# The attention bias moved into the context-times-Wo matrix, and a feed-forward bias matmul of 128 rows

## The chip, the cores and the metric

The kernel runs on one core of one Trainium2 chip. The metric is the device time of one execution in microseconds; before the change it is 1881.78 us, the median of 3 runs (1880.83 to 1887.9).

## What is computed

A graph of 3125 nodes with 256 features and 50000 edges, sorted by destination. The input is normalised by rows (`xn`). Three parts follow:

- a graph convolution over `xn` (gather by source, sum by destination, two matrix products with batch norms),
- four layers of a mixer over the same `xn`, each a linear attention and a feed-forward,
- eight experts with top-2 routing over the normalised sum.

The change lies in the mixer. One layer of it is, cut to what matters:

```
h = layernorm(x) * ln1_g + ln1_b
q = softmax((h @ Wq) * s, over a head's 32 features)
k = softmax((h @ Wk) * s, over all 3125 nodes)
context = einsum('bhnd,bhne->bhde', k, h @ Wv)      # 8 heads, 32 x 32 each
x = x + einsum('bhnd,bhde->bhne', q, context) @ Wo + bo
h = layernorm(x) * ln2_g + ln2_b
x = x + gelu(h @ W1 + b1) @ W2 + b2
```

The q of a node sums to 1 in each of its 8 heads. So a row vector `bo / 8`, added to every row of the matrix `context @ Wo`, adds `bo` to every node's output.

## The kernel before

The 3125 nodes are 25 tiles of 125, in 5 groups of 5 tiles. A product in higher precision is made of three float16 matmuls (`mm3`: high by high, high by low, low by high, for each chunk of 128 of the contraction). Weights are scaled by `W_UP` = 64 and split into a high and a low half as they arrive.

Each engine has its own written-out program, and semaphores order them. A layer has two phases. Phase A goes over the five groups and makes k, q and v and gathers the context (`CTXA`). At its end the context is turned, masked to heads, split (`CTX`) and multiplied by Wo (`m_mm`): the result in the PSUM tile `FFP` is scaled by `RKS`, the reciprocal of k's sum, and split into `M`'s high half by ScalarE (line 1090) and into its low half by VectorE (line 1618).

Phase B then runs step by step over the groups. `attention_out` multiplies the q of a group by `M`, five tiles of six matmuls and one bias matmul, alternately in the two banks of `TM`; for the first group it runs ahead of the first step. A step of group g is, in PE's order: `ff1` (eight chunks of 12 matmuls, with six neighbour sums of the graph part, `aggregate`, between them), the transposes of the previous group's first norm, `attention_out` of group g+1, then `ff2`: five tiles of 24 matmuls and one bias matmul, with the transposes of the second norm of group g+1 (`PT<-IDF,QS`) behind the third and the fourth tile. The next step's `ff1` needs that norm. VectorE takes each tile out of `TM` by adding it to the residual `X` (line 1512), makes the statistics (1517, 1522), normalises (1251) and makes the low halves (1258); ScalarE makes the high halves (959, 961). GpSimd computes the norm's scale (`rstd`, lines 365 to 369), in its program order behind 16 of a step's 24 indirect gathers of the graph part (446). The last step of a layer has no attention.

Both biases are added by a matmul as the last of a tile's accumulation:

```
def bias(out, l, w):
    return pe.matmul(out, SEL[:, ds(l, 1), :]..., BIAS[:, w * D:(w + 1) * D], start=False, stop=True)
```

`BIAS` has 8 rows (for each layer the high and the low half of a bias), `SEL` picks the two of layer l. So this matmul contracts over 8 rows, where the others contract over 125 or 128. VectorE prepares `BIAS` at the start (lines 1362 to 1372) in the same stretch in which it prepares the list of edges; a PE matmul (line 572) waits for both.

SP issues the loads: at each layer's start the parameters (line 296), then the first fifth of the feed-forward weights (300) and edge lists (289).

Of the kernel before, what the change touches and what calls it, by code (L numbers as in the profile page):

```python
# [69 lines left out]
def build(nc, a):  # L70
    ctx = ExitStack()
    with ctx:
# [24 lines left out]
        BIAS = sb("BIAS", [2 * L, 2 * D], F16)  # L97
        SEL = sb("SEL", [2 * L, L, TT], F16)
# [21 lines left out]
        M = sb("M", [P, 2, KC, D], F16)  # L120

# [28 lines left out]
        BSF = hid32[:2 * L, 800:800 + 2 * D]  # L150
        BSR = hid32[:2 * L, 1400:1400 + 2 * D]
        BSH = hid32[:2 * L, 2000:2000 + D].bitcast(F16)
# [60 lines left out]
        names = """edge_consts dst_float list_step bn_step x_loaded xn_hl_hi xn_hl_lo xn_stored z_init ctx_scl fac ctx_turned k_sum consts consts0 prm0_loaded prm_loaded wa_loaded wa_used wa_split wb_loaded wb_used wb_split k_mm k_max v_hi q_max qv_mm qv_evac q_exp q_sum q_rinv q_norm q_turned q_hi q_lo ke ke_turned kt_hi kt_lo ctx_zero ctx_mm ctx_acc ctx_lo m_mm m_hi m_lo ao_mm ao_evac f1_mm g_hi g_lo f2_mm f2_evac eps_ready out_stored held dst_loaded cnt cnt_mm g_list list_ready consts1 bias_step oh_loc oh_done agg_mm agg_add gw_loaded zs z_turned zt t_mm t_evac t_stat bn_mv bn_b xhl_loaded xhl_used th_relu th_hi th_lo y_mm y_evac y_stat r_relu r_turned x1 x_in_loaded x_in_used x_plus mw_loaded mw_used mw_split rw_lo x_tok log_mm log rt comb cbg cb_turned ct cb_mm cb_add e1_mm eg_hi eg_lo e2_mm e_out""".split()  # L213
# [28 lines left out]
        def _(sp):  # L242
# [6 lines left out]
            sp.dma_start(BSF, a["bias"]).then_inc(S["prm0_loaded"], 16)  # L249
# [43 lines left out]
            with sp.Fori(0, L) as l:  # L293

                sp.wait_ge(U1.lo, 15 * l + 13)
                sp.dma_start(PRM[:, :], a["prm"][ds(l, 1)].rearrange("a p c -> p (a c)"))\
                    .then_inc(S["prm_loaded"], 16)
                def load_wb(l, g):
                    sp.wait_ge(S["wb_used"], l * NG + g + 1)
                    sp.dma_start(STB[:, :], a["wb"][ds(l, 1), :, ds(g, 1), :].rearrange("b p a c -> p (b a c)"))\  # L300
                        .then_inc(S["wb_loaded"], 16)

                load_wb(l, 0)
                edges_of(l * NG, range(EXTRA, RING))
# [12 lines left out]
                edges_of(l * NG + NG, range(EXTRA))  # L317
# [38 lines left out]
        def _(pool):  # L356
# [18 lines left out]
            pool.memset(SELF, W_UP).then_inc(S["consts0"], 1)  # L375
            pool.iota(KIDI[:, :], pattern=[[P, 2]], base=0, channel_multiplier=1).then_inc(S["consts0"], 1)
# [3 lines left out]
            pool.wait_ge(S["consts0"], 8)  # L380
# [14 lines left out]
            pool.wait_ge(S["consts0"], 11)  # L395
# [3 lines left out]
            pool.tensor_copy(SEL[:, :, :], SELF).then_inc(S["consts"], 1)  # L399
# [53 lines left out]
            with pool.Fori(0, L) as l:  # L453
# [76 lines left out]
        def _(pe):  # L530
# [49 lines left out]
            def bias(out, l, w):  # L580

                return pe.matmul(out, SEL[:, ds(l, 1), :].rearrange("p a c -> p (a c)"), BIAS[:, w * D:(w + 1) * D],  # L582
                                 start=False, stop=True)
# [32 lines left out]
            def attention_out(l, g, n, first, second):  # L616

                for j in range(TG):
                    if j == 0:
                        pe.wait_ge(*first)  # L620
                        pe.wait_ge(S["q_lo"], 3 * n + 4)
                    if j == 1:
                        pe.wait_ge(*second)
                    if j > 1:
                        pe.wait_ge(S["ao_evac"], n * TG + j)
                    mm3(TM[:TT, j % 2, :D], lambda x, k: ft(x, k, g * GT + j * TT, TT),
                        lambda y, k: M[:, y, k, :], KC, more=True)
                    bias(TM[:TT, j % 2, :D], l, 0).then_inc(S["ao_mm"], 1)
# [314 lines left out]
        def _(act):  # L943
# [135 lines left out]
            with act.Fori(0, L) as l:  # L1079
# [147 lines left out]
        def _(v):  # L1227
# [134 lines left out]
            v.tensor_scalar(BSF[:, 0:D], BSF[:, 0:D], W_UP, None, ALU.mult).then_inc(S["bias_step"], 1)  # L1362
            v.tensor_reduce(EVEN[:, 0:1], IDF[:2 * L, 0:2 * L].rearrange("p (l w) -> p w l", w=2)[:, 0, :], AX, ALU.add).then_inc(S["bias_step"], 1)
            v.tensor_reduce(EVEN[:, 1:2], IDF[:2 * L, 0:2 * L].rearrange("p (l w) -> p w l", w=2)[:, 1, :], AX, ALU.add).then_inc(S["bias_step"], 1)
            v.wait_ge(S["bias_step"], 3)
            v.tensor_copy(BSH, BSF).then_inc(S["bias_step"], 1)
            v.wait_ge(S["bias_step"], 4)
            v.tensor_tensor(BSR, BSF, BSH, ALU.subtract).then_inc(S["bias_step"], 1)
            v.wait_ge(S["bias_step"], 5)
            v.tensor_scalar(BSR, BSR, EVEN[:, 1:2], None, ALU.mult).then_inc(S["bias_step"], 1)  # L1370
            v.wait_ge(S["bias_step"], 6)
            v.scalar_tensor_tensor(BIAS[:, :], BSH, EVEN[:, 0:1], BSR, ALU.mult, ALU.add).then_inc(S["g_list"], 1)
# [222 lines left out]
            with v.Fori(0, L) as l:  # L1595
# [325 lines left out]
```

## Time and profile before

| | |
|---|---|
| time, median of 3 runs | 1881.78 us |
| profiled execution: span, first to last instruction | 1871.9 us |
| mean granted TensorE clock | 0.946 |
| PE busy | 1590.1 us (85%), 11687 matmuls |
| VectorE (DVE) busy | 1228.2 us (66%) |
| ScalarE (ACT) busy | 971.9 us (52%) |
| GpSimd (POOL) busy | 749.6 us (40%) |
| chain that ended last, by engine | PE 56%, DVE 12%, issue 9%, ACT 8%, POOL 6%, DMA 5% |

The profile comes from one execution, for which the page gives the span alone; the runs' times include what lies around it. PE is the matmul engine and PEld its weight loads, which run beside it. "Idle before" is the time that an engine stood still ahead of a group of instructions, with the engine and line that ended it; "issue" is idle time for which nothing is seen that was waited for. A matmul's end is modelled, and the next one starts before it, so periods are read from start to start.

### The profile page before, as it was taken

How to read it: one execution, taken by the hardware profiler on the slowest of the kernel's cores; microseconds unless marked ns; L12 is line 12 of the kernel's file. 1: busy time of each engine (PE TensorE's matmuls, PEld its weight loads, DVE VectorE, ACT ScalarE, POOL GpSimd, SP SyncE). 2: the span in 40 equal slices, each digit the busy share in tenths (PEclk: the TensorE clock that was granted, in tenths of full speed). 3: DMA queues.
4: the chain of work that ended last, by engine and by line, in shares of the span. 5: the costliest groups of instructions: out<-in, count | busy, mean ns of one | idle time of the engine just before them, and what ended most of it. 6: DMA issues, size and time to landing. Idle time of an engine off the chain costs nothing.

```text
span 1871.9 us, 41467 instructions
## 1 busy us (share of the span) xinstructions
PE 1590.1 (85%) x11687; PEld 1258.2 (67%) x11687; DVE 1228.2 (66%) x3619; ACT 971.9 (52%) x2287; POOL 749.6 (40%) x894
## 2 busy tenths in 40 slices
PE   0278799988889998869999896999897868999998
PEld 0156588876668886647888664888775656787776
DVE  4779676758866775976776595777544585555554
ACT  3765455556445564645555454456535734454443
POOL 3243666642466662356665334666432040000000
PEclk9999899999989999989999996999988957999999
DMA  3121222220122221012222102267631220000000
GB/s 99 47 61 31 75 82 81 78 56 19 37 80 81 80 78 39 28 46 82 78 78 67 34 27 59 74 81 76 62 63 60 69 73 1 14 0 14 14 14 15
DMA packets 65651, 100.62 MB, mean 54 GB/s; under 512 B 27620, under 2 KB 46578, under 8 KB 65530
## 3 DMA queue, kind: packets, MB, share of 16 engines
q0 software_dynamic: 23424, 63.99, 15.2%
q1 hardware_dynamic: 42106, 35.17, 6.4%
q8 instruction: 57, 0.93, 0.2%
q14 instruction: 64, 0.52, 0.1%
HBM read 92.72 MB, written 6.40 MB: 53 GB/s over the span
## 4 chain that ended last, share of the span: by engine, by line
PE 56%; DVE 12%; issue 9%; ACT 8%; POOL 6%; DMA 5%; DVEq 1%; ACTq 0%; SPq 0%; POOLq 0%
PE TM L560 24%; PE FFP L560 20%; PE TM L637 4%; POOL KV L446 3%; ACT FT L959 2%; DMA QS<-in_x 2%; PE TM L582 2%; PE PT L711 2%; ACT PT L961 2%; PE PT L552 2%; DMA X<-in_x 2%; POOL RS L367 1%; DVE H L1251 1%; ACT HID L1023 1%; DVE HID L1418 1%
## 5 line engine op out<-in xcount | busy, mean ns | idle before, releaser
L446 POOL DMA_INDIRECT KV<-xn_hl,IDXR x488 | 468.0, 959 | 247.1 <-issue 160.2
L560 PE MATMUL FFP<-FT,WBs 128*128 (+2 forms) x1920 | 286.1, 301 | 16.4 <-DVE FT L1258 10.6
L560 PE MATMUL TM<-WBs,HID 128*125 128x256 f16 x2400 | 286.4, 277 | 7.4 <-DVE X L1512 7.4
L560 PEld LDWEIGHTS TM<-WBs,HID 128*125 128x125 f16 x2400 | 265.7, 138 | 17.0 <-issue 10.1
L959 ACT ACTIVATE FT<-PT,PRM 128x250 f32 (+3 forms) x240 | 132.0, 550 | 244.9 <-PE PT L552 244.9
L560 PEld LDWEIGHTS FFP<-FT,WBs 128*128 128x128 f16 x1920 | 187.1, 99 | 95.9 <-DVE FT L1258 11.4
L1072 ACT ACTIVATE HID<-FFP,PRM 128x375 f16<-128x375 f32 x320 | 168.2, 526 | 138.1 <-PE FFP L560 138.0
L1532 DVE TENSOR_TENSOR HID<-FFP,HID 128x375 f16<-128x375 f32 x320 | 145.7, 478 | 57.8 <-ACT FFP L1074 57.3
L1204 ACT ACTIVATE HID<-FFP,EB 128x375 f16<-128x375 f32 (+1 forms) x160 | 83.7, 523 | 146.1 <-PE FFP L560 146.1
L1074 ACT ACTIVATE FFP<-FFP,PRM 128x375 f32<-128x375 f32 x320 | 159.5, 498 | 0.0
L560 PE MATMUL TM<-KV,HID 128*125 128x256 f16 (+1 forms) x1200 | 153.0, 275 | 5.9 <-DVE X L1836 3.7
L1512 DVE SCALAR_TENSOR_TENSOR X<-TM,X 125x256 f32 (+1 forms) x200 | 84.1, 421 | 112.3 <-PE TM L582 107.9
L560 PE MATMUL TM<-WAs,FT 128*125 128x512 f16 x600 | 145.1, 383 | 14.4 <-DVE QS L1463 13.9
L461 POOL TENSOR_TENSOR QN<-QS,RINV 125x256 f32<-125x256 f32 x100 | 59.0, 615 | 215.1 <-DVE RINV L1475 215.1
L560 PEld LDWEIGHTS TM<-KV,HID 128*125 128x125 f16 x1200 | 131.4, 136 | 19.5 <-DVE X L1814 12.0
L560 PE MATMUL FFP<-FT,KV 128*128 (+2 forms) x960 | 144.0, 300 | 0.3 <-issue 0.3
L1258 DVE TENSOR_TENSOR FT<-PT,FT 128x500 f32 (+1 forms) x132 | 77.5, 588 | 87.5 <-ACT PT L961 87.2
L1814 DVE SCALAR_TENSOR_TENSOR X<-TM,Z,X 125x256 f32 (+1 forms) x200 | 92.6, 477 | 58.8 <-PE TM L560 58.4
L637 PE MATMUL TM<-KV,OH 128*125 128x256 f16 x976 | 127.3, 274 | 2.2 <-DMA KV<-xn_hl,IDXR 1.2
L961 ACT ACTIVATE PT<-PT,PRM 128x250 f32<-128x250 f32 (+1 forms) x240 | 126.1, 525 | 0.0
L552 PE MATMUL PT<-IDF,H 125*128 125x125 f32 x290 | 52.1, 321 | 81.9 <-DVE FT L1258 42.8
L560 PEld LDWEIGHTS FFP<-FT,KV 128*128 128x128 f16 (+1 forms) x960 | 93.6, 99 | 39.7 <-issue 6.0
(224 smaller groups left out, 2773.3 us busy)
## 6 DMA issues: line engine op xcount, KB each, us to landing
STB<-in_wb SPq DMA_DIRECT2D x20, 410.0 KB, 3.3
KV<-xn_hl,IDXR POOLq DMA_INDIRECT x488, 2.8
STA<-in_wa SPq DMA_DIRECT2D x25, 205.0 KB, 3.0
WBs<-in_mw SPq DMA_DIRECT2D x5, 819.5 KB, 4.2
X<-in_x SPq DMA_DIRECT2D x5, 625.0 KB
xn_hl<-KV SPq DMA_DIRECT2D x5, 625.0 KB
QS<-in_x SPq DMA_DIRECT2D x5, 625.0 KB
out<-X SPq DMA_DIRECT2D x5, 625.0 KB
```

Of the source, the lines that this page charges most:

```text
L446: pool.indirect_dma_start(out=GAT[:, r, c, :], out_offset=None, in_=a["xn_hl"], in_offset=bass.IndirectOffsetOnAxis(ap=IDXR[:, r, 2 * c:2 ...
L552: last = pe.transpose(PT[:, i % 2, c * 250 + t * TT:c * 250 + (t + 1) * TT], H[:, 2 * i + t, c * P:(c + 1) * P], IDF[:TT, :TT])
L560: last = pe.matmul(out, lhs(x, k), rhs(y, k), start=(k == 0 and s == 0), stop=(not more and k == chunks - 1 and s == len(PASSES) - 1))
L637: last = pe.matmul(TM[:TT, u % 2, :D], OH[:, u, c, :], GAT[:, u, c, s * D:(s + 1) * D], start=(c == 0 and s == 0), stop=(c == EC - 1 and s ...
L959: act.activation(ft(0, c, g * GT + off, w), ps, ACT.Identity, bias=bias[:, c:c + 1], scale=scale[:, c:c + 1]).then_inc(U.hi, 1)
L961: act.activation(ps, ps, ACT.Identity, bias=bias[:, c:c + 1], scale=scale[:, c:c + 1]).then_inc(U.hi, 1)
L1072: act.activation(HID[:, 0, m, off:off + w], ps, ACT.Gelu, bias=PRM[:, 8 + m:9 + m], scale=1 / W_UP).then_inc(S["g_hi"], 1)
L1074: act.activation(ps, ps, ACT.Gelu, bias=PRM[:, 8 + m:9 + m], scale=1 / W_UP).then_inc(S["g_hi"], 1)
L1204: act.activation(HID[:, 0, 2 * q + m, off:off + w], ps, ACT.Gelu, bias=EB1[:, ds(e * KC + m, 1)], scale=1 / W_UP).then_inc(S["eg_hi"], 1)
L1512: v.scalar_tensor_tensor(x, TM[:TT, j % 2, :D], scale, x, ALU.mult, ALU.add).then_inc(evac, 1)
L1532: v.tensor_tensor(HID[:, 1, m, off:off + w], FFP[:, 2 * (m % 2) + p, :w], HID[:, 0, m, off:off + w], ALU.subtract).then_inc(S["g_lo"], 1)
L1814: v.scalar_tensor_tensor(xt_, TM[:TT, j % 2, :D], CB[:, :, :].rearrange("p t e -> p (t e)")[:, ds(g * (TG * E) + e + j * E, 1)], xt_, ALU. ...
```

## The change

The attention bias leaves `attention_out`. SP loads the layer's `bo` into all 128 rows of `BO`, GpSimd scales it once per layer by `W_UP / HEADS`, and VectorE adds it while it takes the matrix out of PSUM (`MS`); ScalarE then makes the high half of `M` from `MS`, and VectorE the low half. The feed-forward bias stays a matmul, but `SEL` and `BIAS` now have 128 rows, all but 8 of them zero. `BIAS` loses the attention half of its columns, and the step that scaled them.

```
-        BIAS = sb("BIAS", [2 * L, 2 * D], F16)
-        SEL = sb("SEL", [2 * L, L, TT], F16)
+        BIAS = sb("BIAS", [P, D], F16)
+        SEL = sb("SEL", [P, L, TT], F16)
...
+        BO = KV[:, 6144:6144 + D]
+        MS = KV[:, 6400:6400 + KC * D].rearrange("p (c n) -> p c n", c=KC)
...
-            sp.dma_start(BSF, a["bias"]).then_inc(S["prm0_loaded"], 16)
+            sp.dma_start(BSF, a["bias"][:, D:2 * D]).then_inc(S["prm0_loaded"], 16)
...
+                sp.dma_start(BO, a["bias"][ds(l * 2, 1), 0:D].broadcast_to([P, D])).then_inc(S["bo_loaded"], 16)
...
+            pool.memset(SEL[:, :, :], 0.0).then_inc(S["consts0"], 1)
+            pool.memset(BIAS[:, :], 0.0).then_inc(S["consts0"], 1)
...
+                hold(pool, S["bo_loaded"], 16 * l + 16)
+                pool.tensor_scalar(BO, BO, W_UP / HEADS, 0.0, ALU.mult, ALU.add).then_inc(S["bo_up"], 1)
...
-            def bias(out, l, w):
-                return pe.matmul(out, SEL[:, ds(l, 1), :].rearrange("p a c -> p (a c)"), BIAS[:, w * D:(w + 1) * D],
+            def bias(out, l):
+                return pe.matmul(out, SEL[:, ds(l, 1), :].rearrange("p a c -> p (a c)"), BIAS[:, :],
                                  start=False, stop=True)
...
-                        lambda y, k: M[:, y, k, :], KC, more=True)
-                    bias(TM[:TT, j % 2, :D], l, 0).then_inc(S["ao_mm"], 1)
+                        lambda y, k: M[:, y, k, :], KC).then_inc(S["ao_mm"], 1)
...
-                act.wait_ge(S["m_lo"], 3 * l + 1)
-                hold(act, S["m_mm"], l + 1)
                 for m in range(KC):
-                    act.activation(M[:, 0, m, :], FFP[:, 0, m * D:(m + 1) * D], ACT.Copy, scale=RKS[:, m:m + 1])\
-                        .then_inc(S["m_hi"], 1)
+                    act.wait_ge(S["m_sum"], KC * l + m + 1)
+                    act.activation(M[:, 0, m, :], MS[:, m, :], ACT.Copy).then_inc(S["m_hi"], 1)
...
-            v.tensor_scalar(BSF[:, 0:D], BSF[:, 0:D], W_UP, None, ALU.mult).then_inc(S["bias_step"], 1)
...
+                v.wait_ge(S["m_lo"], 3 * l + 1)
+                v.wait_ge(S["bo_up"], l + 1)
+                v.wait_ge(S["m_mm"], l + 1)
                 for m in range(KC):
-                    v.wait_ge(S["m_hi"], KC * l + KC)
-                    v.scalar_tensor_tensor(M[:, 1, m, :], FFP[:, 0, m * D:(m + 1) * D], RKS[:, m:m + 1],
-                                           M[:, 0, m, :], ALU.mult, ALU.subtract).then_inc(S["m_lo"], 1)
+                    v.scalar_tensor_tensor(MS[:, m, :], FFP[:, 0, m * D:(m + 1) * D], RKS[:, m:m + 1],
+                                           BO, ALU.mult, ALU.add).then_inc(S["m_sum"], 1)
+                for m in range(KC):
+                    v.wait_ge(S["m_hi"], KC * l + m + 1)
+                    v.tensor_tensor(M[:, 1, m, :], MS[:, m, :], M[:, 0, m, :], ALU.subtract).then_inc(S["m_lo"], 1)
```

## Rows read from the trace of the kernel before

**Rows 1.** The page's chain that ended last, shares of the span by line.

```profile
PE TM L560 24%; PE FFP L560 20%; PE TM L637 4%; POOL KV L446 3%; ACT FT L959 2%; DMA QS<-in_x 2%; PE TM L582 2%; PE PT L711 2%; ACT PT L961 2%; PE PT L552 2%; DMA X<-in_x 2%; POOL RS L367 1%; DVE H L1251 1%; ACT HID L1023 1%; DVE HID L1418 1%
```

**Rows 2.** The tile BIAS: its weight loads, and what they waited for.

```profile
L582 PEld LDWEIGHTS TM<-BIAS,SEL x200: 127/128/178, 194.2 to 1374.6; 8*125 x100
...
  issue: 36.9, 200
```

**Rows 3.** Timeline of PE in one step (start us, us, operation, [idle before]).

```profile
314.82 0.82 PE L560 MATMUL TM<-M,FT 128*125 128x256 f16 x6
...
320.78 2.83 PE L560 MATMUL TM<-WBs,HID 128*125 128x256 f16 x24 [0.34 <-DVE X L1512]
...
323.54 0.32 PE L582 MATMUL TM<-BIAS,SEL 8*125 8x256 f16 x1
...
323.79 2.83 PE L560 MATMUL TM<-WBs,HID 128*125 128x256 f16 x24
...
329.81 1.07 PE L552 MATMUL PT<-IDF,QS 125*128 125x125 f32 x8
...
330.72 2.79 PE L560 MATMUL TM<-WBs,HID 128*125 128x256 f16 x24
...
337.19 3.37 PE L560 MATMUL FFP<-FT,WBs 128*128 x24 [0.20 <-DVE FT L1258]
```

**Rows 4.** Timeline of DVE in the same step.

```profile
317.42 0.67 DVE L1258 TENSOR_TENSOR FT<-PT,FT 128x500 f32 x1
...
320.22 0.42 DVE L1512 SCALAR_TENSOR_TENSOR X<-TM,X 125x256 f32 x1 [0.24 <-PE TM L582]
...
327.02 1.77 DVE L1251 TENSOR_SCALAR QS<-X,RS,MR 125x256 f32 x5 [2.58 <-POOL MR L369]
...
329.65 0.41 DVE L1512 SCALAR_TENSOR_TENSOR X<-TM,X 125x256 f32 x1
...
334.47 0.68 DVE L1258 TENSOR_TENSOR FT<-PT,FT 128x500 f32 x1 [1.11 <-ACT PT L961]
...
336.65 0.40 DVE L1258 TENSOR_TENSOR FT<-PT,FT 128x250 f32 x1
```

**Rows 5.** Timeline of ACT in the same step.

```profile
316.48 0.57 ACT L961 ACTIVATE PT<-PT,PRM 128x250 f32<-128x250 f32 x1
```

**Rows 6.** Timeline of PE: an attention tile at a layer's start, fourth layer.

```profile
1145.74 1.54 PE L560 MATMUL TM<-M,FT 128*125 128x256 f16 x6
```

**Rows 7.** One window of the fourth layer's first attention, PE busy (count), granted clock.

```profile
1144.00:1153.00 9.00, 9.00 (x35) 0.50 0.31 91
```

**Rows 8.** Timeline of POOL: the first second-norm scale of each of the four layers.

```profile
202.34 0.20 POOL L365 TENSOR_SCALAR VE<-MV 125x5 f32<-125x5 f32 x1 [2.56 <-DVE MV L1522]
...
518.89 0.20 POOL L365 TENSOR_SCALAR VE<-MV 125x5 f32<-125x5 f32 x1 [1.76 <-DVE MV L1522]
...
834.32 0.20 POOL L365 TENSOR_SCALAR VE<-MV 125x5 f32<-125x5 f32 x1
...
1155.19 0.20 POOL L365 TENSOR_SCALAR VE<-MV 125x5 f32<-125x5 f32 x1 [4.98 <-DVE MV L1522]
```

**Rows 9.** Timelines of ACT and DVE: M made in the first layer.

```profile
190.95 0.84 ACT L1090 ACTIVATE M<-FFP,RKS 128x256 f16<-128x256 f32 x2 [0.36 <-PE FFP L750]
...
191.82 0.88 DVE L1618 SCALAR_TENSOR_TENSOR M<-FFP,RKS,M 128x256 f16<-128x256 f32 x2 [0.78 <-ACT M L1090]
```

**Rows 10.** Timeline of SP: the parameter load of the second layer.

```profile
404.35 0.34 SPq L296 DMA_DIRECT2D PRM<-in_prm  x1
```

**Rows 11.** The page's costliest groups: POOL's normalisation of q.

```profile
L461 POOL TENSOR_TENSOR QN<-QS,RINV 125x256 f32<-125x256 f32 x100 | 59.0, 615 | 215.1 <-DVE RINV L1475 215.1
```

**Rows 12.** Timelines of DVE and PE: the bias table and what waits for it.

```profile
72.90 0.74 DVE L1372 SCALAR_TENSOR_TENSOR BIAS<-HID 8x512 f16<-8x512 f16 x1
...
73.70 2.08 PE L572 MATMUL TM<-KV,HID 128*128 128x512 f32 x2 [9.30 <-DVE BIAS L1372]
```

**Rows 13.** Timeline of PE: a feed-forward tile late in the fourth layer.

```profile
1327.41 4.50 PE L560 MATMUL TM<-WBs,HID 128*125 128x256 f16 x24 [1.01 <-DVE X L1512]
```

More of the change, by code:

```diff
@@ L149, in build @@
         SELF = hid32[:2 * L, 200:200 + L * TT].rearrange("p (l c) -> p l c", l=L)
-        BSF = hid32[:2 * L, 800:800 + 2 * D]
-        BSR = hid32[:2 * L, 1400:1400 + 2 * D]
-        BSH = hid32[:2 * L, 2000:2000 + D].bitcast(F16)
+        BSF = hid32[:2 * L, 800:800 + D]
+        BSR = hid32[:2 * L, 1400:1400 + D]
+        BSH = hid32[:2 * L, 2000:2000 + D // 2].bitcast(F16)
         EVEN = hid32[:2 * L, 2300:2302]
@@ L211, in build @@
         UX, U1, U2, U3 = Unit("x"), Unit("1"), Unit("2"), Unit("3")
[L213 removed]
+        names = """edge_consts dst_float list_step bn_step x_loaded xn_hl_hi xn_hl_lo xn_stored z_init ctx_scl fac ctx_turned k_sum consts consts0 prm0_loaded prm_loaded wa_loaded wa_used wa_split wb_loaded wb_used wb_split k_mm k_max v_hi q_max qv_mm qv_evac q_exp q_sum q_rinv q_norm q_turned q_hi q_lo ke ke_turned kt_hi kt_lo ctx_zero ctx_mm ctx_acc ctx_lo bo_loaded bo_up m_mm m_sum m_hi m_lo ao_mm ao_evac f1_mm g_hi g_lo f2_mm f2_evac eps_ready out_stored held dst_loaded cnt cnt_mm g_list list_ready consts1 bias_step oh_loc oh_done agg_mm agg_add gw_loaded zs z_turned zt t_mm t_evac t_stat bn_mv bn_b xhl_loaded xhl_used th_relu th_hi th_lo y_mm y_evac y_stat r_relu r_turned x1 x_in_loaded x_in_used x_plus mw_loaded mw_used mw_split rw_lo x_tok log_mm log rt comb cbg cb_turned ct cb_mm cb_add e1_mm eg_hi eg_lo e2_mm e_out""".split()
         S = {n: sem(n) for n in names}
@@ L379, in _ @@
             pool.iota(EDGI, pattern=[[TT, NT + 1]], base=0, channel_multiplier=0).then_inc(S["consts0"], 1)
-            pool.wait_ge(S["consts0"], 8)
+            pool.wait_ge(S["consts0"], 10)
             pool.tensor_copy(EDGF, EDGI).then_inc(S["edge_consts"], 1)
@@ L394, in _ @@
                                pattern=[[-2, L], [0, TT]], channel_multiplier=1).then_inc(S["consts0"], 1)
-            pool.wait_ge(S["consts0"], 11)
+            pool.wait_ge(S["consts0"], 13)
             pool.affine_select(out=SELF, in_=SELF, compare_op=ALU.is_ge, fill=0.0, base=1,
@@ L398, in _ @@
             hold(pool, S["consts1"], 1)
-            pool.tensor_copy(SEL[:, :, :], SELF).then_inc(S["consts"], 1)
+            pool.tensor_copy(SEL[:2 * L, :, :], SELF).then_inc(S["consts"], 1)
             pool.affine_select(out=heads, in_=heads, compare_op=ALU.is_ge, fill=0.0, base=DH - 1,
@@ L665, in ff2 @@
                     lambda y, k: WBs[:, y, W20 + k * D:W20 + (k + 1) * D], FC, more=True)
-                bias(TM[:TT, j % 2, :D], l, 1).then_inc(S["f2_mm"], 1)
+                bias(TM[:TT, j % 2, :D], l).then_inc(S["f2_mm"], 1)
             def step(l, g, n, free, before, after):
@@ L1361, in _ @@
             v.wait_ge(S["prm0_loaded"], 48)
-            v.tensor_scalar(BSF[:, 0:D], BSF[:, 0:D], W_UP, None, ALU.mult).then_inc(S["bias_step"], 1)
             v.tensor_reduce(EVEN[:, 0:1], IDF[:2 * L, 0:2 * L].rearrange("p (l w) -> p w l", w=2)[:, 0, :], AX, ALU.add).then_inc(S["bias_step"], 1)
             v.tensor_reduce(EVEN[:, 1:2], IDF[:2 * L, 0:2 * L].rearrange("p (l w) -> p w l", w=2)[:, 1, :], AX, ALU.add).then_inc(S["bias_step"], 1)
+            v.wait_ge(S["bias_step"], 2)
+            v.tensor_copy(BSH, BSF).then_inc(S["bias_step"], 1)
             v.wait_ge(S["bias_step"], 3)
-            v.tensor_copy(BSH, BSF).then_inc(S["bias_step"], 1)
+            v.tensor_tensor(BSR, BSF, BSH, ALU.subtract).then_inc(S["bias_step"], 1)
             v.wait_ge(S["bias_step"], 4)
-            v.tensor_tensor(BSR, BSF, BSH, ALU.subtract).then_inc(S["bias_step"], 1)
+            v.tensor_scalar(BSR, BSR, EVEN[:, 1:2], None, ALU.mult).then_inc(S["bias_step"], 1)
             v.wait_ge(S["bias_step"], 5)
-            v.tensor_scalar(BSR, BSR, EVEN[:, 1:2], None, ALU.mult).then_inc(S["bias_step"], 1)
-            v.wait_ge(S["bias_step"], 6)
-            v.scalar_tensor_tensor(BIAS[:, :], BSH, EVEN[:, 0:1], BSR, ALU.mult, ALU.add).then_inc(S["g_list"], 1)
+            v.scalar_tensor_tensor(BIAS[:2 * L, :], BSH, EVEN[:, 0:1], BSR, ALU.mult, ALU.add).then_inc(S["g_list"], 1)
             v.wait_ge(S["cnt_mm"], 2)
```

## The prediction

> **What bounds the kernel now.** I read the chain that ended last first, then the tile BIAS, then one step's timelines engine by engine. The chain lies mostly on TensorE [rows 1]: the feed-forward and attention products of line 560, and 2% on line 582, the bias matmuls themselves. So the reader should first see that a matmul taken out of PE's stream can count, and then ask where it does not.
>
> The 200 bias matmuls have 8 rows. Their weight load is as short as any (128 ns), but PE stands 36.9 us in all ahead of them, 0.185 us each, for nothing that the profile names [rows 2]. The step that starts at 295.5 shows the price [rows 3]. A feed-forward tile of 24 matmuls that follows transposes takes 2.79 us; less the last one's 0.27, that is 23 intervals of 0.11. The bias ends the tile at 320.78 with 23 intervals and starts at 323.54: the group's last matmul begins near 323.34, so 0.20 pass into the bias, and 0.25 pass until the next tile at 323.79. Inside a stream both would be 0.11. The eight transposes at 329.81, of 125 rows, and the 128-row tile behind them (330.72) stand 0.91 apart, 0.11 each: between 125 and 128 rows there is no such gap. I take the few rows to be its cause.
>
> PE does not set the end everywhere. In the same step it waits 0.34 us for DVE's last residual before the feed-forward's second product (320.78), and 0.20 for the layer norm's low part before the next step (337.19) [rows 3]; and the norm cannot start before POOL, behind its gathers, has the scales (327.02) [rows 4].
>
> **The change, part by part.** *Feed-forward bias, 100 times, 128 rows.* A tile period is 3.01 us (320.78 to 323.79). As a 25th ordinary matmul it is 25 x 0.109 = 2.735: 0.275 saved. Bounds from the rows: nothing, if the gap belongs to the place and not to the rows, and 0.34 (0.45 less one interval), if it cost nothing at all. I take 0.275.
>
> The Trainium skill speaks against this part: "TensorE: Matmul & The Clock Gate", section "LDWEIGHTS (loading the stationary operand)", has the load's time set by columns alone, so that a load of few rows takes as long as a full one. The trace agrees on the duration (128 ns), not on the 0.185 us ahead of it. By that rule this part would be worth 0.
>
> *Attention bias, 100 matmuls gone.* On PE each frees 0.45 - 0.11 = 0.34 us; the question is who is next. In the model step DVE takes the first two tiles, then the previous norm's low part (317.42), then tiles three to five with statistics between them, in order [rows 4]. That low part now starts behind the second residual, but it also needs ACT's fourth pass, which ends at 316.48 + 0.57 = 317.05 [rows 5]; with the usual 0.19 behind ACT (my estimate) it can move from 317.42 to 317.24, by 0.18, no more. Behind it DVE runs without a gap except the 0.24 it waits for the last bias (320.22). So the last residual comes 0.18 + 0.24 = 0.42 earlier, not 5 x 0.34 = 1.7.
>
> *One step together.* The next norm's transposes (329.81) come 0.42 + 3 x 0.275 = 1.25 earlier, at 328.56. Four normalised tiles have to be there: 327.02 + 3 x 0.34 + 0.41 = 328.45. POOL sets that, and it leaves 0.1 us. From there the order is transposes, ACT, low parts (334.47, 336.65), next step: 7.38 us (329.81 to 337.19), which keep their length. The other two feed-forward tiles save 0.55 on PE that is not needed: the fourth now waits for DVE's second output tile (329.65 + 0.41 + 0.14 = 330.2, with the 0.14 that lie between 320.22 + 0.42 and 320.78; PE is ready at 329.47), and ends in time for the low part, not before it. So 1.25 a step. Four steps of each layer have both parts: 16 x 1.25 = 20.0. A layer's last step has only the feed-forward: 4 x 5 x 0.275 = 5.5.
>
> *The first attention of a layer.* It runs partly at the lower of TensorE's two levels: six matmuls take 1.54 us [rows 6] at a granted clock of 0.50, 1.2 GHz [rows 7], and 0.82 at 2.4 GHz [rows 3], so a bias is worth up to 0.34 x 1.54/0.82 = 0.6, five 3.0 (estimate). Then POOL makes the scales; what it waits there for DVE is all that can be won: 2.56, 1.76, nothing, 4.98 [rows 8]. I take 1.7 (five at 0.34, the layer whose last tiles are at the higher level), 1.7, 0 and 3.0: 6.4.
>
> *M.* Before, two ACT passes (0.84) and then two DVE passes (0.88) stand one behind the other [rows 9]. After, DVE makes two sums, ACT copies each as it comes, DVE subtracts: six passes instead of four, but three deep and two at a time. Two sums 0.88 with the first ACT pass under the second, the second ACT pass 0.42 behind, one subtraction 0.42 behind that: 1.72, as before. The hand-overs may add 0.3 a layer, or take as much: 0, bounds -1.2 to +1.2 over four layers. What is queued behind the waits is ACT's second norm and DVE's first residual; both need M anyway.
>
> *The bias row.* One more DMA per layer on SP behind the parameter load, whose issue is 0.34 us [rows 10], ahead of a weight load and four edge lists, and one POOL pass of 128 x 256 in the first phase, where a pass of that size is 0.615 us and POOL stands idle 215 us over the kernel [rows 11]. Both are needed some 70 us later: 0; uncovered, 1.0 a layer.
>
> *The start.* The bias table is half as wide and one DVE pass shorter; PE waits for it, 9.3 us [rows 12]. Its last pass is 0.74 for 512 columns; with four such passes halved in part I take 1.0, between 0 and 1.7. Two memsets on POOL come before the first input has landed: 0.
>
> Sum: 20.0 + 5.5 + 6.4 + 1.0 = 32.9 off the profiled span of 1871.9, 1839.0. The runs lie 9.9 above the span in the median (1881.78), which I keep: **1849 us**, 1.7% faster. Its own range, with the bounds above and 0.3 either way on a step, is 1838 to 1860.
>
> **The rivals.** *The few rows don't matter* (the gap comes from the place at a tile's end, and a load of 128 rows pays it too): the feed-forward bias keeps its 0.45. Left are 16 x 0.42 + 6.4 + 1.0 = 14.1: 1868. The 0.185 us ahead of every 8-row load and none at 125 rows speak against it.
>
> *PE bounds the steps after all:* DVE, ACT and POOL follow, as their waits have room. Then a step wins 5 x 0.34 + 5 x 0.275 = 3.1: 49.2 + 5.5 + 6.4 + 1.0 = 62, 1820. For it speaks the chain's share on PE; against it the two waits of 0.34 and 0.20 and the scales at 327.02.
>
> *The clock falls:* with PE now waiting ahead of the fourth feed-forward tile and ahead of the next step, TensorE is granted the lower level there. A tile late in the fourth layer shows it: 1.01 us of waiting ahead of it, and 4.50 instead of 2.79 [rows 13], 1.71 lost. 32 such places would cost 55 against 33 won: 1904. It decides from 20 places on. Against it: the waits would be 0.7 at most, and the present 0.34 and 0.20 leave the tiles behind them at 2.83.
>
> *The change doesn't act:* the time goes into other waits, 1876 to 1881. The 0.185 us ahead of each of the 200 loads, on the engine that holds most of the chain, speak against it.
>
> **How the numbers follow.** Forecast 0.69, few rows don't matter 0.12, PE bounds all 0.10, clock 0.04, no effect 0.05. The range of 8 in 10 holds the forecast's and the first rival's, and reaches part of the way to the second: 1826 to 1869. A measurement of this kernel can tell about 0.5%, 9.4 us, from no change. Faster by more: the first three, 0.91; within: 0.05; slower: 0.04.
>
> **What would show it.** On PE: no idle ahead of the feed-forward bias's load, tiles 2.73 to 2.79 apart; an attention tile at 0.66 and waits on DVE's line 1512 between tiles. Transposes 1.2 to 1.3 earlier within a step, and steps near 40.5 us; if they stay at 41.7, POOL's scales or DVE's order took all. PE's share of waiting ahead of a step rises from 0.2. Wrong would be a 0.2 us gap still ahead of a 128-row load, or 2 us and more between M's product and the first attention tile.

## The result, and the profile after

The changed kernel takes 1856.57 us in the median of 4 runs (1855.06 to 1861.38); the kernel before took 1882.05 beside it (4 runs, 1880.83 to 1887.9). The ratio is 0.9849, with a 95% interval of 0.9819 to 0.9879: 25.5 us faster. Forecast were 32.9 us and a time of 1849, in a range of 1826 to 1869. The direction and the main cause hold; 7 us of the gain are missing, and the parts of the sum came out otherwise than forecast. The span of the profiled execution is 1854.6 (granted clock 0.944), its own time 1856.39.

The page's chain that ended last, shares of the span by engine and by line (to be set against [rows 1]):

```profile
PE 45%; POOL 13%; DVE 13%; issue 11%; DMA 8%; ACT 7%; DVEq 1%; SPq 1%; POOLq 0%; ACTq 0%
PE TM L567 19%; PE FFP L567 18%; POOL KV L451 8%; PE TM L643 3%; DMA QS<-in_x 2%; POOL RS L370 2%; PE PT L717 2%; ACT PT L967 2%; DMA X<-in_x 2%; ACT FT L965 2%; DMA QN<-xn_hl 1%; ACT HID L1029 1%; DVE QS L1255 1%; DVE H L1255 1%; DVE ST L1520 1%
```

The bias line has left the chain, PE's share of it has sunk from 56% to 45%, and POOL's has risen from 6% to 13%, most of it its gathers (KV, line 451; 3% before). That is the first sign of where the missing part went.

Now the bias matmul itself, as before in [rows 2]. The tile BIAS of the kernel after (line, engine, tile, count, min/median/max ns, first and last start, shape):

```profile
L589 PEld LDWEIGHTS TM<-BIAS,SEL x100: 136/137/138, 236.3 to 1347.1; 128*125 x100
L589 PE MATMUL TM<-BIAS,SEL x100: 272/273/273, 236.4 to 1347.2; 128*125 128x256 f16 x100
```

The line "issue: 36.9, 200" of [rows 2] has no successor: nothing stands ahead of the loads any more. The load lasts longer than before (137 against 128 ns), and yet the tile is shorter. PE in the third step of the first layer, which begins at 289.37 (start us, us, operation, [idle before]; to be set against [rows 3]):

```profile
312.64 0.86 PE L567 MATMUL TM<-M,FT 128*125 128x256 f16 x6 [0.51 <-DVE X L1515]
...
314.27 2.83 PE L567 MATMUL TM<-WBs,HID 128*125 128x256 f16 x24 [0.55 <-DVE X L1515]
316.93 0.27 PE L589 MATMUL TM<-BIAS,SEL 128*125 128x256 f16 x1
317.04 2.78 PE L567 MATMUL TM<-WBs,HID 128*125 128x256 f16 x24
319.66 0.27 PE L589 MATMUL TM<-BIAS,SEL 128*125 128x256 f16 x1
319.77 2.78 PE L567 MATMUL TM<-WBs,HID 128*125 128x256 f16 x24
...
322.50 1.02 PE L559 MATMUL PT<-IDF,QS 125*128 125x125 f32 x8
324.49 2.83 PE L567 MATMUL TM<-WBs,HID 128*125 128x256 f16 x24 [0.97 <-DVE X L1515]
...
330.10 0.27 PE L589 MATMUL TM<-BIAS,SEL 128*125 128x256 f16 x1
330.21 3.37 PE L567 MATMUL FFP<-FT,WBs 128*128 x24
```

Three things are to be seen. The tile period (317.04 to 319.77) is 2.73, where it was 3.01: bias and next tile follow at 0.11 each. The transposes start 33.13 us into the step (322.50 - 289.37), where they stood at 34.35 (329.81 - 295.46): 1.22 earlier, and 1.25 were forecast. But the step is shorter by 0.89 only (330.21 - 289.37 = 40.84 against 41.73): behind the transposes PE waits 0.97 for VectorE's second output tile, and the next step's first product (330.21) now stands directly behind the fifth bias, where it had waited for the norm's low part.

The steps of the first two layers, from start to start of `ff1` on PE's timeline, in us:

| | step 1 | step 2 | step 3 | step 4 |
|---|---|---|---|---|
| before, layer 1 | 41.90 | 41.91 | 41.73 | 41.67 |
| after, layer 1 | 40.15 | 40.29 | 40.84 | 40.71 |
| before, layer 2 | 42.24 | 41.97 | 41.71 | 41.68 |
| after, layer 2 | 40.47 | 40.48 | 40.78 | 41.75 |

The second steps of the four layers win 1.62, 1.49, 1.71 and 1.48, more than the 1.25; the third ones 0.89, 0.93, -0.17 and 0.32, the fourth ones 0.96, -0.07, 0.84 and -1.36. All 16 steps together win 13.7 of the 20.0 forecast.

What sets the third and fourth steps stands on POOL's timeline. Before, in the step that begins at 337.19 (start us, us, operation, [idle before]):

```profile
340.58 0.20 POOL L369 TENSOR_TENSOR MR<-MV,RS 125x5 f32<-125x5 f32 x1
...
341.51 1.06 POOL L417 TENSOR_TENSOR WAs<-STA,WAs 128x410 f32 x1 [0.22 <-POOL STA L415]
346.96 1.06 POOL L446 DMA_INDIRECT KV<-xn_hl,IDXR  x1 [4.38 <-PE TM L637]
```

After, in the same place:

```profile
321.16 0.20 POOL L372 TENSOR_TENSOR MR<-MV,RS 125x5 f32<-125x5 f32 x1
...
332.41 0.20 POOL L368 TENSOR_SCALAR VE<-MV 125x5 f32<-125x5 f32 x1 [0.54 <-DVE MV L1525]
...
333.97 0.20 POOL L372 TENSOR_TENSOR MR<-MV,RS 125x5 f32<-125x5 f32 x1
...
334.90 1.06 POOL L422 TENSOR_TENSOR WAs<-STA,WAs 128x410 f32 x1 [0.22 <-POOL STA L420]
340.34 1.06 POOL L451 DMA_INDIRECT KV<-xn_hl,IDXR  x1 [4.38 <-PE TM L643]
...
360.35 0.20 POOL L368 TENSOR_SCALAR VE<-MV 125x5 f32<-125x5 f32 x1
...
361.90 0.20 POOL L372 TENSOR_TENSOR MR<-MV,RS 125x5 f32<-125x5 f32 x1
```

And SP (SPq is the sequencer that issues the loads) between 325 and 350, after:

```profile
336.37 0.34 SPq L313 DMA_DIRECT2D STA<-in_wa  x1
337.70 10.46 SPq L291 DMA_DIRECT2D IDXR<-in_edges  x6
```

Read together, these rows form a loop. POOL splits the staged k, q and v weights (334.90, ends at 335.96). Only then may SP load the next ones into the same buffer (336.37), and the edge lists are issued behind that load (337.70). The first gather, which needs a list, runs at 340.34, 2.64 behind that issue and 4.38 behind the split. The profile puts the wait down to PE's `TM L643`, which frees buffers; that the list decides is tested below. Sixteen gathers follow, 1.25 us apart, and behind the last one the next second-norm scales (VE at 360.35, without a wait, MR at 361.90). VectorE normalises from these, makes one-hots and the second output tile; PE waits for that tile, makes the last two feed-forward tiles; VectorE takes their moments; POOL the first-norm scales (332.41 after a wait of 0.54); and then splits again. From MR at 321.16 to MR at 361.90 the loop takes 40.74, and that is the step. Before, the step was 41.7, POOL waited 1.55 us there for the moments, and the fourth feed-forward tile followed the transposes without a wait (330.72 [rows 3]), so the loop was open at that place.

The second steps are not yet held by the loop: at the start of those of the first three layers POOL waits 1.38 to 1.61 us for the moments, and 0.54 to 0.56 in the steps behind them (nothing in two of them, of which more below).

The fourth step of the fourth layer is a case of its own: it takes 45.57 before and 46.93 after. POOL's first gather waits 7.39 us there before and 10.52 after, where some 4.4 are usual, and in the kernel after the profile names the list itself:

```profile
1278.42 1.07 POOL L451 DMA_INDIRECT KV<-xn_hl,IDXR  x1 [10.52 <-DMA IDXR<-in_edges]
```

Why the lists are slow there, in both kernels, is not shown. Without this step the other 15 win 15.0 of 18.75 forecast.

### The profile page after: what moved, and what is told of

Its sections match the earlier page's. It is cut to its first block, busy times and chain, and to the rows that moved or that the text cites. A ratio compares the mean times of both kernels' runs of the same rounds, so it can differ in the third digit from the quotient of the medians.

```text
span 1854.6 us, 41308 instructions
## 1 busy us (share of the span) xinstructions
PE 1535.4 (83%) x11587; PEld 1249.1 (67%) x11587; DVE 1227.2 (66%) x3626; ACT 972.2 (52%) x2287; POOL 753.4 (41%) x900
## 4 chain that ended last, share of the span: by engine, by line
PE 45%; POOL 13%; DVE 13%; issue 11%; DMA 8%; ACT 7%; DVEq 1%; SPq 1%; POOLq 0%; ACTq 0%
PE TM L567 19%; PE FFP L567 18%; POOL KV L451 8%; PE TM L643 3%; DMA QS<-in_x 2%; POOL RS L370 2%; PE PT L717 2%; ACT PT L967 2%; DMA X<-in_x 2%; ACT FT L965 2%; DMA QN<-xn_hl 1%; ACT HID L1029 1%; DVE QS L1255 1%; DVE H L1255 1%; DVE ST L1520 1%
## 5 line engine op out<-in xcount | busy, mean ns | idle before, releaser
L567 PE MATMUL TM<-WBs,HID 128*125 128x256 f16 x2400 | 278.5, 274 | 20.1 <-DVE X L1515 20.1
L567 PEld LDWEIGHTS TM<-WBs,HID 128*125 128x125 f16 x2400 | 264.6, 137 | 26.6 <-issue 13.7
L643 PE MATMUL TM<-KV,OH 128*125 128x256 f16 x976 | 128.1, 275 | 4.1 <-DMA KV<-xn_hl,IDXR 2.9
```

What stands on the lines that cost most here:

```text
L567: last = pe.matmul(out, lhs(x, k), rhs(y, k), start=(k == 0 and s == 0), stop=(not more and k == chunks - 1 and s == len(PASSES) - 1))
L643: last = pe.matmul(TM[:TT, u % 2, :D], OH[:, u, c, :], GAT[:, u, c, s * D:(s + 1) * D], start=(c == 0 and s == 0), stop=(c == EC - 1 and s ...
```

## The experiments

All times are medians; "before" was run on the same chips, beside the first four kernels with 1882.51 (23 runs), beside the next four with 1880.61 (11), beside the last three with 1878.03 (11).

**The two halves alone.** The attention part, with the feed-forward bias left at 8 rows:

```diff
-  return pe.matmul(out, SEL[:, ds(l, 1), :]..., BIAS[:, :],
+  return pe.matmul(out, SEL[:2 * L, ds(l, 1), :]..., BIAS[:2 * L, :],
```

> The attention half of the change alone: bo is added into M, the feed-forward bias keeps a matmul of 8 rows. Theory A (the parts add up as in the prediction's sum: 16 x 0.42 in the steps, and some 10 us at the layers' first attentions, as the trace of the changed kernel shows): 17 us under the kernel before, 1865. Theory B (a ring through POOL, SP and the edge lists holds a middle step at about 40.8 us, whoever saves): the first attentions' 10 us and up to 0.5 a step, 1863 to 1866; the halves then add up to more than the whole change.

Measured: 1872.18 (ratio 0.993, 0.9904 to 0.9956), second and third steps 41.1 to 41.6. And the kernel before with both bias matmuls over 128 rows:

```diff
-  BIAS = sb("BIAS", [2 * L, 2 * D], F16)
-  SEL = sb("SEL", [2 * L, L, TT], F16)
+  BIAS = sb("BIAS", [P, 2 * D], F16)
+  SEL = sb("SEL", [P, L, TT], F16)
...
+  pool.memset(SEL[:, :, :], 0.0)
+  pool.memset(BIAS[:, :], 0.0)
...
```

> The other half alone: both biases stay matmuls, both with 128 rows (all but 8 of them zero). No gap ahead of their weight loads is expected in the trace. Theory A: 16 x (3 x 0.275 + 0.1) + 5.5 + about 5 at the first attentions = 25 us, then with the other half's 17 the whole would have given 42, not 25.5. Theory B: middle steps come down from 41.7 to 40.8 to 41 us and not below, 12 + 5.5 + 5 = 22 us under before, 1859.

Measured: 1858.33 (ratio 0.987, 0.9827 to 0.9912), second steps 40.2 to 40.5 and third steps 40.8 (41.6 in the third layer), which are those of the whole change. So 128 rows in both bias matmuls bring 24.2 us, the attention part alone 10.3, and the whole change 25.5, not 34.5. The two are not exact halves: the second kernel widens the attention's bias matmuls too, so that part of the attention's gain is in both. The feed-forward's rows with an attention bias of 8 rows were not run; beside the attention part they are worth the 15.6 us from 1872.18 to 1856.57, where 13.2 + 5.5 = 18.7 were forecast. The gap belongs to the rows and not to the place at a tile's end: the rival that gave the feed-forward part nothing falls. That something else holds the steps is not shown by these sums; the next edit tests it.

**The edge lists out of the loop.** On SP, the lists of the next step ahead of the load that waits for POOL's split:

```diff
 with sp.Fori(0, NG - 1) as g:
-    next_wa(l, g)
     edges_of(l * NG + g + 1)
+    next_wa(l, g)
```

In the whole change:

> The changed kernel, and on SP the next group's six edge lists are issued ahead of the next weight load instead of behind it, so that they no longer wait for POOL's weight split (about 3.4 us of the ring). Theory B: the first gather of a step starts at about 6 us instead of 9.8 to 10.2, the scales stand some 3.5 us earlier, middle steps fall from 40.8 to about 40.3, PE's idle in the third chunk (0.6) shrinks: 6 to 10 us under the changed kernel, 1847 to 1851. Theory C (the steps are held by PE and by the order of DVE's work alone): the scales come earlier but nothing moves, 1855 to 1858.

and in the kernel before:

> The same reordering on SP in the kernel before, as the control. In the kernel before the scales stand at 31.5 us in a step and the transposes that need them at 34.4, so theories B and C both expect no change beyond 3 us: 1879 to 1884. If it gains 6 us and more, the ring already held the kernel before.

Measured: after, 1847.32 (0.9808, 0.9762 to 0.9853), third steps 39.94 to 40.06; before, 1881.63 (0.9985, 0.9948 to 1.0022), second to fourth steps unchanged at 41.6 to 42.1. The same edit is worth nothing before and some 9 us after, by the medians (7.7 by the ratios, whose intervals overlap; the slowest of its six runs, 1853.62, lies under the fastest of the whole change, 1855.06). POOL in the reordered kernel after:

```profile
331.15 0.20 POOL L368 TENSOR_SCALAR VE<-MV 125x5 f32<-125x5 f32 x1 [2.38 <-DVE MV L1525]
...
333.65 1.06 POOL L422 TENSOR_TENSOR WAs<-STA,WAs 128x410 f32 x1 [0.22 <-POOL STA L420]
336.55 1.06 POOL L451 DMA_INDIRECT KV<-xn_hl,IDXR  x1 [1.83 <-PE TM L643]
```

SP there:

```profile
333.93 13.00 SPq L291 DMA_DIRECT2D IDXR<-in_edges  x6
347.27 0.33 SPq L313 DMA_DIRECT2D STA<-in_wa  x1
```

and PE at the end of its third step:

```profile
323.03 2.79 PE L567 MATMUL TM<-WBs,HID 128*125 128x256 f16 x24
...
329.51 1.67 PE L567 MATMUL FFP<-FT,WBs 128*128 x11 [0.62 <-DVE FT L1262]
```

The first gather again stands 2.62 behind the issue of the list (336.55 - 333.93), though only 1.83 behind the split instead of 4.38: it is the list that it waits for; POOL has 2.38 us to spare at the moments instead of 0.54; the wait of 0.97 ahead of the fourth feed-forward tile is gone (323.03), and what is late ahead of the next step is the norm's low part again, as the forecast had it. With the loop cut, third and fourth steps win 1.55 to 1.8 each against before in the first three layers.

**TensorE's work taken away in the loop's presence.** The feed-forward's bias matmul left out:

```diff
-      lambda y, k: WBs[:, y, W20 + k * D:W20 + (k + 1) * D], FC, more=True)
-  bias(TM[:TT, j % 2, :D], l).then_inc(S["f2_mm"], 1)
+      lambda y, k: WBs[:, y, W20 + k * D:W20 + (k + 1) * D], FC).then_inc(S["f2_mm"], 1)
```

> The whole change without any bias matmul in the feed-forward (the feed-forward's second bias is left out of what is computed): 100 matmuls of 0.109 us less on TensorE. Ring theory: only the last two tiles of a step lie in the loop, so a middle step wins 0.1 to 0.2 us; the layers' last steps win up to 0.55 each; together 3 to 5 us, 1851 to 1854, middle steps 40.6 to 40.8. Rival, TensorE's own work binds the steps: 0.55 a step, 20 steps, 11 us, 1845, middle steps 40.2 to 40.3.

Measured: 1857.72 (1853.84 to 1860.76), no faster at all. The third step of the first layer is 40.62, by 0.22 shorter, as the two tiles of 0.11 that lie in the loop would have it, but those of the second and third layers are shorter by 0.09 and 0.04 only; the fourth feed-forward tile there waits 1.01 for VectorE. The rival with 11 us falls, and the loop theory's 3 to 5 are not seen in the time either; the runs' granted clocks are 0.939 to 0.942, under the 0.944 to 0.950 of the whole change, so a gain of that size could be hidden.

**Another link of the loop.** On VectorE the second output tile ahead of the fourth one-hot:

```diff
   if after:
       normalise(U2, n + 1, g + 1, H2)
-      one_hot(n + 1, 3)
   out(1)
   st1(0)
+  if after:
+      one_hot(n + 1, 3)
```

> The whole change, and DVE makes the feed-forward's second output tile and its statistics ahead of the fourth one-hot of the next step instead of behind it. Ring theory (middle steps are bound by the loop norm scales, second output tile, last feed-forward tiles, second moments, POOL's split, SP's next load, edge lists, 16 gathers, norm scales): the fourth feed-forward tile no longer waits so long, the loop is 0.4 to 0.6 us shorter, middle steps 40.2 to 40.4 instead of 40.8; 8 to 12 such steps, so 3 to 6 us less than with the whole change alone, 1851 to 1854. Rival, TensorE's own work and the norm bind the steps: the second tile is on neither, steps stay at 40.8 and the time at 1856 to 1857, or the later one-hot costs something.

Measured: 1855.53 (1849.73 to 1861.91), which is no change. The third step of the first layer went from 40.84 to 40.37, as forecast, that of the second from 40.78 to 40.73 only, and the fourth steps of the first three layers won 0.05 to 0.2. VectorE's work up to the norm's low part is the same in sum, and PE now waits 0.46 for that low part ahead of the last two transposes in the step. So the link is there, and cutting it exposes another wait beside it; the first and last steps of the layers were longer in the profiled execution (40.6 to 41.4, 37.9 to 40.5), so that its total doesn't tell what the link is worth. Both reorderings together:

> The whole change with both reorderings: on SP the next step's edge lists ahead of the wait for the next weights, and on DVE the second output tile ahead of the fourth one-hot. Ring theory: with the edge lists out of the loop the middle steps (39.95 to 40.1 with the first reordering alone) are bound by TensorE and the norm, so that the second reordering adds nothing or up to 0.3 us a step: 1842 to 1848. Rival, the loop through the second output tile still binds: 0.4 to 0.6 a step more, 1838 to 1842.

Measured: 1847.8 (0.9809, 0.9772 to 0.9845), third steps 39.95 to 40.21. This is the time of the lists' reordering alone; once the lists are out, the second output tile sets nothing.

**What the attention part is worth beside the rows.** The kernel before with 128 rows in both bias matmuls, and the lists first:

> Before, with both bias matmuls over 128 rows (the bias stays a matmul in each attention tile) and on SP the next step's edge lists ahead of the wait for the next weights. With the whole change and the same reordering the middle steps were 39.95 to 40.1 us and the time 1847. If only the loop through SP and POOL had hidden the worth of the removed attention matmul, it shows here: steps 40.3 to 40.5, time 1850 to 1854. If the rows alone bring all that the steps can take (the norm's scales come from POOL at the same time either way), steps are 39.95 to 40.1 here too and the time is 1846 to 1850.

Measured: 1843.78 (0.9826, 0.9789 to 0.9863), third steps 39.99 to 40.30. Without moving the attention bias at all the steps are as short. The five bias matmuls of 0.11 that it keeps in a step cost nothing that can be measured. The intervals of this kernel and of the other two with the lists first overlap; which of the three is the best can't be told. Their medians lie 9 to 13 us under that of the whole change; by the ratios to the kernel before, which was run beside each, it is 4 to 8 us.

**What the gap is.** The feed-forward's bias over 64 of the 128 rows:

```diff
-  return pe.matmul(out, SEL[:, ds(l, 1), :]..., BIAS[:, :],
+  return pe.matmul(out, SEL[:64, ds(l, 1), :]..., BIAS[:64, :],
```

> The whole change with the feed-forward's bias matmul over 64 rows instead of 128 (only the first rows are not zero, so the sum is the same). If the gap of 0.09 us ahead of a bias matmul and 0.14 us behind it belongs to any change between a full and a smaller number of rows, it comes back: tile period 3.01 us, middle steps 41.1 to 41.4, time 1872 as with the attention part alone. If it belongs to few rows (32 or fewer) only, the tile period stays at 2.73 and the time at 1856.

Measured: 1874.03 (one run). PE in a feed-forward product:

```profile
279.05 2.83 PE L567 MATMUL TM<-WBs,HID 128*125 128x256 f16 x24
281.82 0.32 PE L589 MATMUL TM<-BIAS,SEL 64*125 64x256 f16 x1
282.07 2.83 PE L567 MATMUL TM<-WBs,HID 128*125 128x256 f16 x24
```

The period is 3.02, and 17.5 us of idle time stand again ahead of the 100 loads: half the rows pay as 8 do. The same with 96 rows:

> The whole change with the feed-forward's bias matmul over 96 rows (the rest stays: its neighbours have 128). With 64 rows the bias stood 203 ns behind the tile's last matmul and the next tile 250 ns behind it, with 128 rows 109 and 109, and transposes of 125 rows stand at 109 too. Theory one, the gap comes at 64 rows and below: 109 and 109, tile period 2.73, time 1855 to 1860. Theory two, it comes with fewer than some number between 96 and 125 rows: 203 and 250, tile period 3.01, time near 1874.

Measured: 1855.27 (one run), the time of the whole change, and on PE:

```profile
279.58 2.78 PE L567 MATMUL TM<-WBs,HID 128*125 128x256 f16 x24
282.20 0.27 PE L589 MATMUL TM<-BIAS,SEL 96*125 96x256 f16 x1
282.31 1.02 PE L559 MATMUL PT<-IDF,QS 125*128 125x125 f32 x8
```

0.11 behind the bias, and 2.73 for the tile: no gap. The limit lies between 64 and 96 rows. Last, in the kernel with the attention part alone, two bias matmuls of 8 rows in a row, so that the bias is added twice:

```diff
+  pe.matmul(out, SEL[:2 * L, ds(l, 1), :]..., BIAS[:2 * L, :], start=False, stop=False)
   return pe.matmul(out, SEL[:2 * L, ds(l, 1), :]..., BIAS[:2 * L, :],
```

> The attention part alone (feed-forward bias over 8 rows), with each of the 100 feed-forward bias matmuls made twice in a row, so that the bias is added twice. Theory one, the price is paid at the change between 128 rows and 8, once on the way in and once on the way out: the second matmul stands 109 ns behind the first, the tile period is 3.01 + 0.11 = 3.12 us and a middle step is at most 0.3 us longer than with one (41.1 to 41.4). Theory two, each matmul of few rows pays by itself, for its own slow load: the second stands 200 to 250 ns behind the first, tile period 3.2 to 3.26 us, a middle step 0.6 to 0.8 longer.

```profile
280.88 0.32 PE L589 MATMUL TM<-BIAS,SEL 8*125 8x256 f16 x1
281.04 0.27 PE L591 MATMUL TM<-BIAS,SEL 8*125 8x256 f16 x1
281.23 2.83 PE L567 MATMUL TM<-WBs,HID 128*125 128x256 f16 x24
284.00 0.32 PE L589 MATMUL TM<-BIAS,SEL 8*125 8x256 f16 x1
```

The period (280.88 to 284.00) is 3.12: the second one adds 0.11, as an ordinary matmul would, so the price is paid once for the way from full rows to few and back. How it is spread was expected otherwise: 0.16 to the second one and 0.19 behind it, not 0.11 and 0.25. The time was 1881.23 (one run), and the second to fourth steps of the first layer were 0.36 to 0.39 longer than with one, a little more than the 0.3 allowed.

## Why the forecast was right, and where not

*The gap.* Right in cause and size. A tile period of 2.735 was forecast and 2.73 measured; 96 rows behave as 125 and 128, 64 as 8. The Trainium skill's "TensorE: Matmul & The Clock Gate", section "LDWEIGHTS (loading the stationary operand)", by which a load of few rows lasts as long as a full one, comes near the load's duration (128 ns over 8 rows, 137 over 128); taken for the whole price it would have made this part worth 0, and it was worth 15.6 us beside the attention part. The forecast called the load of 8 rows "as short as any"; before, the 128 x 128 loads of `FFP<-FT,WBs` take 98 ns, so that holds only among the loads of 125 columns (136 ns for `TM<-WBs,HID`).

*The step.* Right in size up to the transposes (1.22 measured, 1.25 forecast), but by luck in its terms. `ff1` became 0.34 longer, as PE waits 0.59 in it for VectorE (at 296.69), where it waited 0.25 (at 302.44). So the previous norm's low part stands 22.12 into the step (311.49 below), not 0.18 earlier than its 21.96 before. VectorE's run from there to the last residual then took 2.24 (to 313.73) instead of 2.80 (317.42 to 320.22 [rows 4]), 0.56 less, where 0.24 were counted. Together that is 0.40, for 0.42. Behind the transposes the working is wrong in one step: the fourth feed-forward tile "ends in time for the low part, not before it". The working took POOL's scales to be ready at a fixed distance from the step's start: VectorE's norm at 327.02 - 295.46 = 31.56 [rows 4]. VectorE after:

```profile
311.49 0.68 DVE L1262 TENSOR_TENSOR FT<-PT,FT 128x500 f32 x1 [0.38 <-ACT PT L967]
...
313.73 0.41 DVE L1515 SCALAR_TENSOR_TENSOR X<-TM,X 125x256 f32 x1
...
321.40 1.77 DVE L1255 TENSOR_SCALAR QS<-X,RS,MR 125x256 f32 x5 [3.60 <-POOL MR L372]
...
324.03 0.41 DVE L1515 SCALAR_TENSOR_TENSOR X<-TM,X 125x256 f32 x1
...
330.53 0.42 DVE L1515 SCALAR_TENSOR_TENSOR X<-TM,X 125x256 f32 x1 [0.67 <-PE TM L589]
```

The norm starts 32.03 us into the step (321.40 - 289.37), 0.47 later than taken. The scales hang on the gathers, these on the edge lists, these on POOL's split in the step before, and that on the last residual, which now waits for PE (330.53, 0.67). So the second output tile (324.03) and the fourth feed-forward tile come later in the step, and the fifth no longer ends ahead of the low part. The forecast named the place ("if they stay at 41.7, POOL's scales or DVE's order took all"), counted a margin of 0.1 us there, and did not follow the scales back through SP to the previous step. That is the term of 1.25 for 16 steps: about right for the first two steps of a layer, 11.3 us measured for 10.0; 2.3 for 10.0 in the last two, with the -1.36 of the fourth layer's slow lists in it.

*Two steps with a price of their own.* The fourth step of the second layer and the third of the third layer are 41.75 and 41.91. Two windows of after, the third and fourth steps of the second layer (stretch, length, busy times with counts, granted clock, DMA share, GB/s):

```profile
599.82:640.59 40.77, 38.14 (x321) 33.47 (x319) 29.73 (x98) 24.43 (x57) 26.63 (x32) 1.00 0.29 79
640.59:682.34 41.75, 38.14 (x321) 33.51 (x319) 29.77 (x98) 24.43 (x57) 29.06 (x34) 1.00 0.31 85
```

PE, VectorE and ScalarE do the same work at the full clock; POOL is busy 2.4 us longer, as one gather more falls into the window at either end. The gathers are as many as elsewhere, 8 between MR and the next VE, but behind the first of them POOL stands still:

```profile
632.41 1.07 POOL L451 DMA_INDIRECT KV<-xn_hl,IDXR  x1 [0.65 <-issue]
635.24 0.95 POOL L451 DMA_INDIRECT KV<-xn_hl,IDXR  x1 [1.75 <-issue]
...
643.83 0.20 POOL L368 TENSOR_SCALAR VE<-MV 125x5 f32<-125x5 f32 x1
```

The pause is 1.45 longer than the usual 0.30, and the reserve of 0.56 that POOL had at the moments in the step before is gone: VE starts at 643.83 without a wait. The same pause stands at the same gathers in the kernel before, where POOL's larger reserve takes it up and the steps stay at 41.68 and 41.74; in the two kernels that have the whole change and the lists first, these steps are 39.94 to 40.21. So it is the loop again, without a reserve.

*The attention.* Its 0.42 a step showed when it was made alone (0.5 to 0.8 in the second steps, 0.1 to 0.6 in the third), and vanished beside 128 rows in both bias matmuls, where each attention tile has already lost most of the bias's price. The two parts' gains were added, though both push the same wait on the norm's scales. The first attentions of the layers, from M to the first step, were to give 6.4 and gave 11.1 in the profile; but the same stretch takes 78.1 us before and 67.0, 66.3, 67.5, 69.6 and 73.3 in five kernels that all have the edit. Much of this is where the lower clock falls. In the second layer after, phase A with M took 91.84 at a granted clock of 0.94 and the first attention 16.14; with both reorderings it was 89.32 at 1.00 and 18.36, nearly the same sum. Taken together over the four layers, the two stretches became 8.7 shorter after, 6.0 with the attention part alone and 6.8 with 128 rows in both bias matmuls. So the size of 6.4 is borne out and no more than that. That the third layer would win nothing stays open: it won 2.3 in the profile after, and 0.06 in two of the five kernels.

*M, the bias row and the start.* From the last product with Wo to the first attention tile 2.20 to 2.35 us passed before and 2.26 to 2.41 after: the extra hand-over is some 0.1 us a layer, 0.4 in all, for a forecast of nothing within 1.2. VectorE and ScalarE make M in the depth that was counted:

```profile
188.85 0.88 DVE L1622 SCALAR_TENSOR_TENSOR KV<-FFP,RKS,KV 128x256 f32<-128x256 f32 x2
189.82 0.82 DVE L1626 TENSOR_TENSOR M<-KV,M 128x256 f16<-128x256 f32 x2
```

Nothing on this way waits for the bias row's load or for POOL's pass on it. The table's last pass takes 0.47 instead of 0.74 [rows 12], and the first layer's start came 0.45 earlier, not 1.0. One execution does not tell: the nine profiles of kernels with the edit begin it between 99.2 and 100.8, 100.1 in the mean, the four without it between 100.4 and 102.1, 101.1 in the mean, which fits the 1.0.

*The last steps of the layers.* 5.5 forecast, 4.2 measured: -0.16, 0.85, 2.46 and 1.08. In the first two layers the granted clock is 1.00 before and after; in the third it is 0.96 before and 1.00 after, so part of the 2.46 is the clock's. In the second the step went from 37.25 to 36.40 instead of winning 1.375. In the first it is 37.42: the gathers' pause lies just ahead of it. With both reorderings, and the pause at the same gather, it is 35.94 in the first three layers, 1.31 under 37.25. So the term was about right for PE's work, and the loop kept part of it back.

*The rivals.* PE bounding all (1820) is excluded by the waits of 0.97 and by the kernel without the feed-forward bias. The falling clock in the steps did not come: behind the wait of 0.97 the tile lasts 2.83, and the granted clock is 1.00 in every second and third step of a layer, before and after; in the fourth layer's fourth step it is 0.96 in both kernels.

*What the forecast had not got.* The span was taken from one execution and the 9.9 us from there to the median as a constant. It isn't one: the profiled execution after has 1.8 us between span and time, and those of the experiments have 1.7 to 1.9. The profiled execution before was a quick one (1871.9 + 1.8 makes about 1874). How much two executions can differ where nothing was changed is seen at the end. From the last layer's end to the end of the span, before and then after:

```profile
1374.40:1871.90 497.50, 432.91 (x3055) 339.80 (x3053) 269.63 (x653) 236.89 (x478) 43.79 (x41) 0.90 0.10 30
```

```profile
1347.10:1854.60 507.50, 437.94 (x3055) 342.72 (x3053) 270.44 (x653) 237.05 (x478) 44.12 (x42) 0.89 0.10 30
```

The stretch holds the same 3055 matmuls and is 10 us longer, at a lower mean granted clock. Among the 23 runs of before beside the first experiments the two with a mean clock of 0.950 took 1871.71 and 1873.14, the one with 0.930 took 1899.07: the time goes with how much of it TensorE spends at the lower of its two levels, 1.2 GHz. So between the two profiled executions 17.3 us are gained, 27.3 ahead of this last part and -10 in it; between the medians 25.5. To the 27.3 the steps gave 13.7, the layers' last steps 4.2, phase A with M and the first attentions 8.7, the start and the stretches between layers 0.7. So the parts fell short of the 32.9 by 5.6, chiefly in the steps. The other two differences, the 10 us at the end and the 9.9 taken for 1.8, nearly cancel, and the sum of the three is the 7.5 us by which the profiled run missed 1849. That the total came so near is partly luck.

## What to carry over

When a shortened engine leaves a margin of 0.1 us somewhere, follow that other engine back through its queues until the path meets itself: a load issued in order behind one that waits can tie a step to the step before, and then removed work is no longer worth its length. Two edits that push the same wait are to be priced together, and tested alone and together. Take a span and the time around it from the same execution, and compare parts that a change doesn't touch, before a difference is put down to the change.

## What was not expected of the hardware

A matmul over 64 rows between matmuls over 128 lengthens a tile's period by 0.28 us (3.02 against 2.73 to 2.74), as one over 8 does; over 96 rows it lengthens it by nothing. The price is paid once for a run of two few-row matmuls, not for each. In all 13 profiles POOL stands still 1.75 to 1.77 us, instead of 0.30, ahead of the 114th, 210th, 306th and 402nd gather, each 96 behind the last; its cause is not shown. And the mean granted clock differs between 0.930 and 0.950 in runs of the same code, and with it the time by 27 us, as much as the change itself; what decides it was not tried.
